# A mixer block and a gated feed-forward on one core: another order of work at the start of each swiglu pass, sums moved from GpSimd to VectorE in the feed-forward, and three sets of gate-up tiles in turn

### Which function is being tuned?

```python
# x: [1, 4096, 512]; weights of the mixer f32, of the feed-forward 4-bit with f16 scales by groups of 128
def attn(x, w_qkv, w_swiglu, w_out):                 # mixer, no softmax
    q, k, v = split(rms(x) @ w_qkv.T, 3)
    q, k = rms(q), rms(k)
    w = exp(k)
    y = sigmoid(q) * (cumsum(w * v) / (cumsum(w) + 1e-06))   # along the 4096 tokens
    u, g = split(y @ w_swiglu.T, 2)                  # 2 x 2048
    return x + u * silu(g) @ w_out.T
def ffn(x):                                          # I = 1408
    gate, up = split(x @ dequant(gate_up).T, 2)
    y = (silu(gate) * up) @ dequant(down).T
    return y / sqrt(mean(y * y) + 1e-6)
h = layernorm(x) * (1 + ca) + sa                     # ca, sa, ga, cb, sb, gb: silu(c) @ wmod
x = x + ga * attn(h)
h = layernorm(x) * (1 + cb) + sb
x = x + gb * ffn(h)
```

### What does the change do?

In the mixer ScalarE does `silu(b, 0)` ahead of the first two `n_split` of the block before, and `s2_exp` follows `high(b, 1)` instead of `silu(b, 1)`. VectorE does `hidden(b, 0)` ahead of `inverse(KSQ)`, k is normalised in two halves beside steps 0 and 1, and q with its reciprocal in one go beside step 2. In block 0 GpSimd waits for the last low half of y before it adds the squares of k, and VectorE does one `modulation` at step 1 instead of step 5. In the feed-forward the sums `add_x`, `add_n` and `add_y` go from GpSimd to VectorE with moved places, `A` and `HH` are used in turn by three across the blocks, and a third opening in each block is done by VectorE.

```diff
@@ mixer, scalar @@
                         sqrt(KSQ, b + 1)
+                for j in range(FT):
+                    silu(b, j)
+                    if s2 and j == 0 and not first:
                         n_split(b - 1, 0)
                         n_split(b - 1, 1)
-                for j in range(FT):
-                    silu(b, j)
-                    if s2 and j == 1:
-                        s2_exp(b + 1)
...
                     high(b, j)
+                    if s2 and j == 1:
+                        s2_exp(b + 1)
@@ mixer, gpsimd, block 0 @@
                     split_low(PG[1])
+                    pool.wait_ge(Y_low, DT)
                     early_add_squares(KSQ, 1)
@@ mixer, vector @@
-                if s2 and norm:
-                    inverse(KSQ, b + 1)
...
-                        if j == 0 and not norm:
+                        if j == 0:
                             inverse(KSQ, n)
-                        if j == 0:
-                            s2_norm_k(n)
-                        if j == 0 and norm:
+                        if j in (0, 1):
+                            s2_norm_k(n, range(2 * j, 2 * j + 2))
+                        if j == 1 and norm:
                             n_lower(b - 1, 0)
                             n_lower(b - 1, 1)
-                        if j == 1 and norm:
+                        if j == 2 and norm:
                             inverse(QSQ, n)
-                        if j in (1, 2):
-                            s2_norm_q(n, range(2 * j - 2, 2 * j))
+                        if j == 2:
+                            s2_norm_q(n)
...
-                    if not norm and j in (5, 6, 7):
-                        modulation(j - 3)
+                    if not norm and j in (1, 6, 7):
+                        modulation({1: 2, 6: 3, 7: 4}[j])
@@ feed-forward @@
-        def slot(j):
-            return 2 if j == I_T - 1 else j % 2
+        def slot(b, j):
+            return (I_T * b + j) % 3
...
-        ADD_X = {8: 0, 11: 1, 12: 2}
+        ADD_X = {10: 0, 11: 1, 12: 2}
-        ADD_N = {23: 0, 24: 1, 27: 2}
+        ADD_N = {24: 0, 25: 1, 28: 2}
-        ADD_Y = {11: 0, 12: 1, 15: 2}
+        ADD_Y = {12: 0, 13: 1, 16: 2}
-        OPENS = [(Y_MEAN // DT, 4), (Y_MEAN // DT, 6)]
+        OPENS = [(Y_MEAN // DT, 4), (Y_MEAN // DT, 6), (Y_MEAN // DT + 1, 0)]
...
-        def slot_free(eng, done, b, j):
+        def slot_free(eng, b, j):
+            if I_T * b + j >= 3:
+                eng.wait_ge(HH_low, I_T * b + j - 2)
...
         @block.vector
         def _(dve):
+            def add_y(b, n):
+                dve.wait_ge(y_squared, DT * b + n + 2)
...
+                nc.vector.tensor_tensor(RSY[:], RSY[:] if n else SQY[:, 0, :], SQY[:, n + 1, :], ALU.add).then_inc(y_sum, 1)
```

### What did one profiled run look like?

How to read it: one execution, slowest core, us unless ns; L and a number is a source line. 1 busy time by engine, 2 the same in 40 slices (tenths; PEclk the granted TensorE clock), 3 DMA queues, 4 the chain that set the end, 5 groups by cost and what they waited for, 6 DMA issues and landing times. The chain is left out here.

```text
span 1922.9 us, 24592 instructions
## 1 busy us (share of the span) xinstructions
PE 1865.1 (97%) x8378; PEld 830.0 (43%) x8378; DVE 1382.3 (72%) x1819; ACT 927.0 (48%) x1422; POOL 863.1 (45%) x620
## 2 busy tenths in 40 slices
PE   6999999999999999999999999999999999999997
PEld 2444444444444444444444444444344444444443
DVE  6988668676767776776877686664577667767767
ACT  6753444235334423523533441121576776776774
POOL 2755434233324423422332321221677776776775
PEclk9999999999999999999999999999999999999999
DMA  8312220210202112021111102313310111011011
GB/s 312 131 55 66 77 71 24 76 63 22 82 9 70 62 40 70 11 88 36 48 55 37 49 30 65 95 32 114 126 45 17 50 66 60 7 66 66 1 45 66
DMA packets 71406, 120.44 MB, mean 63 GB/s; under 512 B 5024, under 2 KB 33696, under 8 KB 69664
## 3 DMA queue, kind: packets, MB, share of 16 engines
q1 hardware_dynamic: 71328, 119.45, 18.5%
HBM read 80.11 MB, written 39.32 MB: 62 GB/s over the span
## 5 line engine op out<-in xcount | busy, mean ns | idle before, releaser
L739 PE MATMUL bank<-Y,wsw 128*128 128x512 f16 x3072 | 689.1, 380 | 20.0 <-ACT late L952 12.4
L739 PEld LDWEIGHTS bank<-Y,wsw 128*128 128x128 f16 x3072 | 299.1, 98 | 392.9 <-ACT late L952 15.9
L1154 POOL TENSOR_TENSOR late<-late 128x512 f16<-128x512 f32 x128 | 174.1, 1360 | 634.6 <-ACT late L960 633.8
L2162 DVE SCALAR_TENSOR_TENSOR f_A<-bank,gu_s,f_A 128x512 f32<-128x512 f32 x352 | 260.8, 743 | 150.5 <-ACT f_A L1964 147.7
L714 PE MATMUL bank<-late,wout 128*128 128x512 f16 x1536 | 352.4, 379 | 0.4 <-POOL late L1154 0.4
L2051 POOL TENSOR_TENSOR f_A<-f_A 128x512 f32<-128x512 f32 x175 | 269.3, 1539 | 152.5 <-DVE f_A L2162 152.3
L1964 ACT ACTIVATE f_A<-bank,gu_s 128x512 f32<-128x512 f32 x336 | 229.4, 685 | 141.5 <-PE bank L1894 126.3
L1856 PE MATMUL bank<-f_HH,f_down_hi 128*128 128x512 f16 x704 | 265.8, 379 | 4.2 <-POOL f_HH L2063 2.8
L1220 DVE TENSOR_TENSOR late<-late,bank 128x512 f32<-128x512 f32 x128 | 87.7, 685 | 226.9 <-PE bank L739 217.9
L952 ACT ACTIVATE late<-bank 128x512 f32<-128x512 f32 x128 | 76.4, 597 | 329.7 <-PE bank L739 313.1
L714 PEld LDWEIGHTS bank<-late,wout 128*128 128x128 f16 x1536 | 150.1, 98 | 188.9 <-issue 12.7
(11 more groups left out here) (226 smaller groups left out, 2087.9 us busy)
## 6 DMA issues: line engine op xcount, KB each, us to landing
X<-xT SPq DMA_DIRECT2D x14, 1024.0 KB, 5.9
room<-packed SPq DMA_DIRECT2D x48, 176.0 KB, 2.4
h_scratch<-X SPq DMA_DIRECT2D x8, 1024.0 KB, 4.2
f_X<-x_scratch SPq DMA_DIRECT2D x8, 1024.0 KB, 5.5
x_scratch<-X SPq DMA_DIRECT2D x28, 256.0 KB, 2.2
h_scratch<-SQ SPq DMA_DIRECT2D x28, 256.0 KB, 2.2
outT<-f_X SPq DMA_DIRECT2D x7, 1024.0 KB, 4.2
room<-wswT SPq DMA_DIRECT2D x4, 1024.0 KB, 6.5
```

Source lines behind the costliest of these rows:

```text
L739: mm = nc.tensor.matmul(out[:], wsw[:, pw, k, col:col + P], Y[:, px, k, :], start=(k == 0 and pw == 0 and px == 0), stop=(k == DT - 1 and ...
L1154: nc.gpsimd.tensor_tensor(UG[:, j % 2, 1, :], G, UG[:, j % 2, 0, :], ALU.subtract).then_inc(UG_low, 1)
L2162: nc.vector.scalar_tensor_tensor(a, EV[ev_bank(j, m, steps)][:], gu_s[:, which * I_T + j, g:g + 1], a, ALU.mult, ALU.add).then_inc(by_dve, 1)
```

### What were the times without the change?

| | before |
|---|---|
| time, median of 3 (range) | 1922.98 us (1922.55 to 1924.14) |
| profiled execution, its time and span | 1924.64 us, 1922.9 us |
| mean granted clock of TensorE | 0.993 |
| PE busy, share of the span | 1865.1 us, 97% |
| DVE busy | 1382.3 us, 72% |
| ACT busy | 927.0 us, 48% |
| POOL busy | 863.1 us, 45% |
| PE busy from 500 to 670 us (mixer) | 167.80 of 170.00 us |
| DVE busy from 1380 to 1922 us (feed-forward) | 394.97 of 542.00 us |

### What was expected?

The prediction took TensorE to bound the kernel, busy 1865.1 of 1922.9 us. Its terms, 15 (mixer) + 2 (prologue) + 2 (feed-forward), less 1 (new waits), made 18 us saved: 1905 us, range 1899 to 1914.

### Faster or slower?

Run time went down by 1.7%.

The changed kernel took 1891.38 us (median of 4, 1890.42 to 1891.95), the kernel before 1923.32 us (median of 4, 1922.55 to 1924.14). The ratio is 0.9833, 95% interval 0.9816 to 0.985: 31.9 us less, 1.7%. The forecast was 1905 us with a range of 1899 to 1914, so the side was right and the gain came out nearly twice as large.

What follows compares the result with a forecast made beforehand.

Steps and rivals of the forecast that it cites:

- The silu is done before TensorE asks for it, and the product no longer stands behind the reciprocal: Swiglu starts in the mixer: with the silu first, the gate bank fills about one product (2.6 us) before the up bank.
- 14 to 16 us of the 16.0 as saved: Mixer: of TensorE's waits, 12.4 us for the silu and 3.6 us for VectorE's product, nearly all saved; 15 in the sum.
- A us or two of new waits over all blocks, from VectorE's crowded step 2: Mixer: step 2 on VectorE grows to about 9.5 us against TensorE's 7.7 us; 1 us taken off the sum.
- Some 2 us in the prologue: Prologue, before swiglu: holding GpSimd back shortens the chain for which TensorE waited 3.94 us; some 2 us less.
- 1 to 3 us in the feed-forward, from three sets and a freer GpSimd: Feed-forward: TensorE waits little, 2.8 us for the low half; three sets and a freer GpSimd may give 1 to 3 us.
- The tail after the last product stays: End of the kernel: the time after the last product was expected not to change.
- The slower side, 1928 us: Mixer waits of 3 us in each of 7 blocks, feed-forward stalls of 1 us or more; slower by over 0.2%: 0.04.

### Why the side was right and the size was not

**The main cause** of the gain is the order of two engines at each start of swiglu in the mixer, where the second gate product needs the first silu and the second up product needs the first product on VectorE. Both stood behind work that nobody wanted yet, two high halves of a norm on ScalarE and a reciprocal of 3.3 us on VectorE, and VectorE's second product behind two low halves of that norm. With these two orders changed and nothing else the kernel took 1908.99 us beside 1923.58 us before, 14.6 of the 31.9 us, and the stretch from the mixer's first output product to its last fell from 1229.8 to 1214.5 us, 15.3 us. It takes both: with the silu moved alone the kernel took 1923.75 us beside 1923.46 us, and TensorE waited 16.2 us for VectorE's product instead; with VectorE's order alone it took 1919.39 us, and the 12.4 us of waits for the silu stayed. The second cause is the feed-forward (8.7 us by the starts of its matmuls, 7.8 us timed with its part of the change less the third tile set), the third one modulation moved in block 0 (1919.28 beside 1923.58 us, 5.1 us in the mixer's stretch), the fourth GpSimd's wait in the prologue (4.1 us, read from the trace; it was run only together with an edit of the feed-forward, whose stretch is read apart).

**The steps that failed** are three terms of the sum that were too small: the feed-forward, taken as 2 us, was 8.7 us; block 0 of the mixer, whose wait I had taken for one more start, gave another 5.1 us, by one modulation moved; the prologue, taken as 2 us, was 4.1 us. A fourth term, 1 us of new waits, never came. The steps, one by one:

- *"The silu is done before TensorE asks for it, and the product no longer stands behind the reciprocal": right.* In the trace after, 48 matmuls run in one piece at the start of swiglu.
- *"14 to 16 us of the 16.0 as saved": the figure held for the starts by luck, its account was wrong, and the mixer gave 20.5 us.* I took the listed waits of 12.4 us for the silu and 3.6 us for the product as if all of them stood at the starts, and as an upper bound. By the list of the kernel with the modulation moved alone, the starts account for 10.2 and 2.3 us, 12.5 us; the rest is in block 0. Yet the starts were worth 15.3 us. A matmul is shown with 0.38 us, but matmuls in a row start 0.216 us apart, so each wait is listed some 0.16 us short, 1.8 us over 11 waits; and a gap of 0.17 us ahead of the second up product of most starts isn't listed at all, some 0.8 us. That makes 15.1 us. The starts of the matmuls in the trace of before say the same: five starts lose 1.90, 0.17 and 0.62 us each, the sixth 1.73 us, 15.2 us together. Two errors, waits that belonged elsewhere and losses that the list leaves out, cancelled.
- *Block 0, which the prediction passed over: 5.1 us.* There ScalarE's split of a weight waited 9.59 us for a modulation of VectorE, and a silu behind the split came 2.2 us late. I had read this wait as one more start, and the moved modulation as of no account. After that wait the granted clock fell in the kernel before (0.50, 1.2 GHz, from 170 to 173 us of the span; 24 matmuls took 6.94 instead of 5.34 us), which cost nothing of its own: with the three tile sets alone the clock stayed up at this place, a wait behind it was longer, 2.41 instead of 1.32 us, with one more of 0.32 us, and the mixer's stretch was 1229.8 us in both.
- *"A us or two of new waits over all blocks, from VectorE's crowded step 2": wrong, there were none.* From 330 to 1180 us of the span TensorE is busy without a break in the trace after (each window of 170 us has 170.00 us busy). The slack of a later product was large enough.
- *"Some 2 us in the prologue": mis-sized, 4.1 us.* With GpSimd held back VectorE's product of two tiles in SBUF took 0.69 instead of 1.69 us and the two low halves of y behind it 0.68 each instead of 1.75 and 1.03 us, and the wait of TensorE fell from 3.94 to 1.53 us: 2.4 us for the "some 2". The Trainium skill, "SBUF — State Buffer", section "Who interferes with whom", says that a VectorE instruction with two SBUF inputs contends with a GpSimd instruction that reads SBUF; the trace agrees, 1.69 us beside GpSimd's additions, 0.69 us without. What I left out is the clock: after the wait of 3.94 us the first 24 matmuls took 7.03 us, with the clock at 0.56 on average over the first 2.5 us, and after the wait of 1.53 us they took 5.34 us at 1.00. That is 1.7 us more. With GpSimd's wait put in and only the third opening beside it, the clock stayed at 1.00 too. The Trainium skill, "TensorE: Matmul & The Clock Gate", section "What's actually happening", has an idle array at half rate and activity releasing it; the traces agree, with 0.56 on average behind the wait of 3.94 us and 0.50 behind one of 5.6 us in the kernel with VectorE's order alone. The rest of the 5.0 us between the two traces here lies ahead of that wait, and the way to the first output product varies by 2.2 us among the eight traces without this edit.
- *"1 to 3 us in the feed-forward, from three sets and a freer GpSimd": mis-sized and with the wrong part named, it was 8.7 us.* The three sets did nothing that can be measured: alone they took 1923.84 us beside 1923.07 us before, and without them the rest of the feed-forward's change kept 8.3 of the 8.7 us. The largest part is one that I didn't speak of, the third opening by VectorE. It takes an opening from ScalarE just behind its table loads, and together with GpSimd's wait in the prologue, the rest as before, it shortened the feed-forward's stretch by 5.0 us. The sums on VectorE gave the rest, but only in company: alone, with their changed places, they made the kernel slower (1926.01 beside 1923.46 us). By the timeline a quarter of a reciprocal then stood in VectorE's backlog behind ScalarE's late opening, where it had run while VectorE idled for ScalarE; with the third opening beside them the same places cost nothing. What of the slowdown is owed to the reciprocal's place, and what to the added sums, stays open. I had looked at the 2.8 us of one row of waits; by the starts of the matmuls (what each lies beyond 0.216 us behind the last, the 32-bit ones left out) the feed-forward lost 14.6 us in 46 gaps before, most of them of 0.1 to 0.5 us, and 5.9 us in 15 after. What moved to VectorE was 27 additions and not 24.
- *"The tail after the last product stays": right, 14.3 us before and 14.2 us after.*
- *The slower side, 1928 us.* With the sum's own gains of 19 us its terms (21 us in the mixer, 1 us or more in most of eight blocks) make 1930 us or more. Neither of its waits came in the changed kernel.

So the forecast of 18 us came out as 31.9 us measured (34.3 us in the two profiled executions): 5.5 us more in the mixer, 6.7 us in the feed-forward, 2.1 us or more in the prologue with what lies ahead of it, and 1 us of new waits that never came.

### What carries over to other kernels?

Where TensorE takes turns with two engines, look at the first step of each pass and give each engine's answer to it ahead of everything that was queued at the seam; and do it on both engines, since the wait that ends last hides the one behind it. Size what a wait costs by the spacing of the matmuls around it and by the granted clock behind it, and take the list of waits as a lower bound. Judge the parts of a balance between engines together: an opening moved off the engine that loads tables made room that the moved sums needed.

### What did the runs show of the hardware?

Waits of TensorE of 3.9 and 5.6 us at the end of the prologue were followed by the clock at its lower level for a few us, waits of 1.5 us weren't. A wait of 2.2 us in block 0 was followed by the fall in the kernel before (0.50 from 170 to 173 us) and by none with the three sets alone (1.00 there). In block 0 the fall was paid out of a later wait for VectorE, and the mixer's stretch was 1229.8 us with and without it. In the prologue 24 matmuls took 1.7 us more, and the first output product came 12.9 instead of 11.2 us after the wait. One VectorE instruction of 128x512 took 4.54 us beside a GpSimd instruction of 4.51 us on a tile of 128x2048, where its neighbours take 0.68 us: here a long GpSimd instruction held back a short one on VectorE nearly to its own end.
